# Row sums of the last batch's softmax as products with ones on TensorE

**Trace summary.** One profiled execution on the slowest core, in us unless ns is written; L12 is line 12 of the kernel. 1 busy time (PEld: TensorE's weight loads), 2 busy tenths in 40 slices (PEclk: granted clock), 3 DMA queues, 4 the chain that ended last, 5 costly groups with the idle time before them and its releaser, 6 DMA issues.

```text
span 1133.3 us, 22539 instructions
## 1 busy us (share of the span) xinstructions
PE 1077.9 (95%) x8122; PEld 844.0 (74%) x8122; DVE 896.8 (79%) x2716; ACT 853.8 (75%) x1559; POOL 49.5 (4%) x41
## 2 busy tenths in 40 slices
PE   6989999999999999999999999999999998978895
PEld 4868768877788777887788777887778876755653
DVE  3967678887898779887798769887798776877985
ACT  1381488678976889678887789768895798868895
POOL 0000100010000100001000100000000100001000
PEclk9999999999999999999999999999999998999998
DMA  6010120003000110102101030102101020002000
GB/s 215 1 38 1 36 58 1 1 1 85 1 20 10 43 43 1 29 1 56 29 1 29 1 84 2 29 2 51 35 2 29 1 57 10 4 26 65 2 11 20
DMA packets 37565, 32.19 MB, mean 28 GB/s; under 512 B 3664, under 2 KB 30288, under 8 KB 37456
## 3 DMA queue, kind: packets, MB, share of 16 engines
q1 hardware_dynamic: 37456, 30.75, 9.9%
HBM read 13.96 MB, written 4.19 MB: 16 GB/s over the span
## 4 chain that ended last, share of the span: by engine, by line
PE 84%; ACT 6%; DVE 6%; issue 3%; DMA 0%; POOL 0%; SPq 0%; DVEq 0%; POOLq 0%; ACTq 0%
PE px L463 19%; PE pturn L566 17%; PE px L511 10%; PE po L587 9%; PE pscore L556 8%; PE px L438 5%; PE px L431 3%; PE px L537 2%; PE px L481 2%; DVE sm L1169 2%; ACT sm L884 2%; ACT pt L893 2%; PE px L473 1%; PE px L545 1%; PE px L491 1%
## 5 line engine op out<-in xcount | busy, mean ns | idle before, releaser
L1169 DVE CUSTOM_DVE_ANT_0 sm<-pscore,mask 128x512 f32<-128x512 f32 x512 | 332.7, 688 | 99.1 <-PE pscore L556 64.3
L893 ACT ACTIVATE pt<-pturn 128x512 f32<-128x512 f32 x473 | 257.2, 599 | 148.6 <-PE pturn L566 118.6
L884 ACT ACTIVATE sm<-sm,nb 128x1024 f32<-128x1024 f32 x256 | 296.1, 1157 | 12.7 <-DVE nb L1173 12.3
L566 PE MATMUL pturn<-ident,sm 128*128 128x128 f32 x2048 | 269.2, 275 | 14.9 <-ACT pt L893 10.8
L566 PEld LDWEIGHTS pturn<-ident,sm 128*128 128x128 f32 x2048 | 236.5, 141 | 53.2 <-issue 26.5
L463 PE MATMUL px<-hx,pw 128*128 128x257 f32 x1024 | 239.3, 382 | 1.8 <-DVE pw L1033 1.8
L463 PEld LDWEIGHTS px<-hx,pw 128*128 128x128 f32 x1024 | 190.5, 191 | 31.9 <-issue 4.9
L556 PE MATMUL pscore<-kst,qst 96*128 96x512 f16 x512 | 157.2, 382 | 6.3 <-DVE mx L1169 5.3
L511 PEld LDWEIGHTS px<-h2x,pw 128*128 128x128 f32 x1024 | 124.0, 193 | 9.2 <-issue 2.5
L511 PE MATMUL px<-h2x,pw 128*128 128x129 f32 x1024 | 127.8, 277 | 0.8 <-DVE pw L1060 0.4
L587 PE MATMUL po<-pt,vs 128*32 128x256 f32 x1920 | 114.5, 382 | 0.0
(11 more groups left out here) (132 smaller groups left out, 1108.9 us busy)
## 6 DMA issues: line engine op xcount, KB each, us to landing
el<-in_x SPq DMA_DIRECT2D x8, 512.0 KB, 4.3
pt<-in_adj SPq DMA_DIRECT2D x1, 4096.0 KB, 14.8
xin<-in_x SPq DMA_DIRECT2D x8, 512.0 KB, 4.4
qst<-xin SPq DMA_DIRECT2D x32, 128.0 KB, 2.7
kst<-rrep SPq DMA_DIRECT2D x32, 128.0 KB, 2.6
out_y<-on SPq DMA_DIRECT2D x15, 256.0 KB, 2.5
qst<-xin SPq DMA_DIRECT2D x32, 64.0 KB, 2.2
kst<-rrep SPq DMA_DIRECT2D x32, 64.0 KB, 2.0
```

Source lines behind the costliest of these rows:

```text
L566: last = nc.tensor.transpose(pturn[:, jt * P:(jt + 1) * P], sm[:, n % NS, jt * P:(jt + 1) * P], ident[:, :])
L884: nc.scalar.activation(sm[:, n % NS, :], sm[:, n % NS, :], ACT.Exp, bias=nb[:, n:n + 1], scale=SCALE, accum_out=den[:, n:n + 1]).then_inc( ...
L893: nc.scalar.activation(dst[:, columns], pturn[:, columns], ACT.Copy).then_inc(side.sem, 1)
L1169: nc.vector.tensor_tensor_reduce(out=sm[:, n % NS, columns], in0=pscore[:, columns], in1=mask[:, n // H, columns], scale=1.0, scalar=LEAST ...
```

**Old kernel.**

- time, median of 3 runs: 1132.82 us (1132.05 to 1135.31)
- profiled execution, its own time: 1134.99 us
- profiled execution, span: 1133.3 us
- PE busy: 1077.9 us, 95%
- DVE busy: 896.8 us, 79%
- ACT busy: 853.8 us, 75%
- PEld (weight loads) busy: 844.0 us, 74%
- mean granted TensorE clock: 0.99 of full speed

**Task.**

```python
# 8 graphs of 1024 nodes, 128 features; adj (1024, 1024), symmetric with a diagonal
def gat(inp, mask, W, a):                    # one graph attention layer
    h = inp @ W
    e = leaky_relu((h @ a[:F])[:, :, None] + (h @ a[F:])[:, None, :], 0.2)
    e = where(mask > 0, e, -9e15)            # or no mask
    return elu(softmax(e, axis=2) @ h)

def L0(x, adj):
    out = relu(x @ mlp1_w + mlp1_b)
    out = elu(gat(relu(out), None, W_fc, a_fc)) + out
    out = relu(out @ mlp2_w + mlp2_b)
    return relu(elu(gat(relu(out), adj, W_hand, a_hand)) + out)

def L1(x, adj):                              # attention, 4 heads of 32
    q, k, v = (heads(x @ w.T + b) for w, b in ((wq, bq), (wk, bk), (wv, bv)))
    scores = where(adj == 0, -inf, q @ k.T / sqrt(32))
    return merge(softmax(scores) @ v) @ wo.T + bo

x = layernorm(x + L0(x, adj))
x = layernorm(x + L1(x, adj))
```

**Patch.** In the last batch ACT's exponential leaves no row sum. After each tile's products with the values, TensorE multiplies the same turned exponentials by a 128x32 stationary operand of ones, which adds the sums, already turned and spread over the 32 rows of the head, in a bank of `px`. DVE clamps them, takes their reciprocal into `on` and multiplies `po` by it. The last batch's places `den` and `rdn` become empty, and the other places of the last two batches are other ones.

```diff
--- before.py
+++ after.py
@@ -67,33 +67,33 @@
         "right_by_dve": (),
     },
     -2: {
-        "xT": (-3,), "r1": (-2, -1), "h": (0, 0, 1, 1, 2, 3, 3, 4), "top1": (5,), "rows1": (6,), "factors1": (7,),
-        "weights": (8, 9, 9, 9, 11, 12, 12, 13, 13, 14, 14, 14, 14, 15, 17, 17),
-        "att1": (8, (1, 0, 1, 1, 2, 4, 9, 2, 9, 10, 2, 0, 0, 9, 4, 4, 6)), "elu": (21, 23, 25), "z": (23, 26),
-        "r2": (25, 28), "h2": (29, 29), "top2": (30,), "factors2": (30,), "over": (31, 32, 33, 34, 34, 34, 35, 37),
-        "att2": (37, (6, 1, 20, 12, 7, 7, 0, 11)), "min": (45,), "elu2": (44, 45), "residual1": (47, 48),
-        "variance": (50,), "norm1": (51,), "x1T": (51,), "q": (52,), "k": (53,), "v": (59,), "den": (18, 33),
-        "rdn": (22, 37), "mul": (23, 38), "proj": (27, 42), "ln2": (29, 44), "norm2": (33, 47),
-        "products": ((6, 2), (6, 2), (8,), (6, 2)), "turn_first": (0, 1, 2, 4, 6, 7, 9, 22, 24, 27, 28, 29),
-        "exp_first": (0, 1, 2, 3, 6, 8, 11, 18, 20, 22, 23, 26, 30),
-        "max_late": (0, 1, 4, 5, 9, 18, 20, 21, 22, 24, 25, 26), "scores_late": (13, 19, 24, 25, 26),
+        "xT": (-3,), "r1": (-2, -1), "h": (0, 0, 1, 2, 2, 3, 4, 4), "top1": (5,), "rows1": (6,), "factors1": (7,),
+        "weights": (8, 9, 9, 10, 11, 12, 12, 12, 13, 14, 14, 14, 15, 15, 16, 18),
+        "att1": (11, (3, 0, 7, 6, 2, 13, 8, 2, 0, 6, 3, 2, 4, 8)), "elu": (20, 23, 25), "z": (23, 26),
+        "r2": (25, 28), "h2": (29, 29), "top2": (30,), "factors2": (30,), "over": (31, 32, 33, 34, 34, 35, 35, 37),
+        "att2": (36, (1, 5, 16, 12, 10, 4, 4, 4, 8)), "min": (45,), "elu2": (45, 45), "residual1": (46, 48),
+        "variance": (49,), "norm1": (51,), "x1T": (51,), "q": (52,), "k": (53,), "v": (59,), "den": (18, 33),
+        "rdn": (21, 36), "mul": (23, 39), "proj": (28, 40), "ln2": (29, 44), "norm2": (33, 48),
+        "products": ((8,), (6, 2), (8,), (5, 3)),
+        "turn_first": (0, 1, 2, 3, 4, 7, 8, 9, 13, 15, 19, 21, 23, 24, 26, 31),
+        "exp_first": (0, 1, 3, 6, 8, 11, 13, 15, 18, 19, 20, 21, 22, 23, 26, 30),
+        "max_late": (0, 1, 5, 9, 13, 21, 22, 24, 25, 26), "scores_late": (9, 12, 13, 14, 16, 18, 24, 26, 30),
         "right_by_dve": (),
     },
     -1: {
-        "xT": (-3,), "r1": (-2, -1), "h": (0, 0, 1, 1, 2, 2, 3, 4), "top1": (5,), "rows1": (6,), "factors1": (8,),
-        "weights": (10, 10, 10, 10, 11, 12, 12, 12, 13, 13, 13, 14, 14, 16, 17, 18),
-        "att1": (10, (3, 0, 1, 11, 2, 4, 9, 3, 6, 3, 1, 2, 5, 3, 11)), "elu": (20, 23, 25), "z": (24, 26),
+        "xT": (-3,), "r1": (-2, -1), "h": (0, 0, 0, 1, 2, 2, 3, 4), "top1": (5,), "rows1": (6,), "factors1": (8,),
+        "weights": (9, 10, 10, 10, 10, 11, 12, 12, 13, 13, 13, 13, 14, 18, 18, 19),
+        "att1": (10, (1, 1, 2, 8, 6, 2, 7, 8, 3, 2, 1, 8, 4, 0, 11)), "elu": (19, 22, 25), "z": (24, 26),
         "r2": (25, 28), "h2": (29, 30), "top2": (31,), "factors2": (31,), "over": (31, 32, 34, 34, 34, 35, 35, 35),
-        "att2": (32, (1, 0, 0, 3, 5, 0, 5, 14, 8, 4, 8, 1, 15)), "min": (45,), "elu2": (45, 46),
-        "residual1": (47, 48), "variance": (49,), "norm1": (50,), "x1T": (51,), "q": (52,), "k": (53,), "v": (60,),
-        "den": (20, 29, 30), "rdn": (21, 30, 34), "mul": (22, 30, 35), "proj": (24, 32, 35), "ln2": (25, 32, 40),
-        "norm2": (27, 35, 41),
-        "products": ((2, 0, 1, 0, 2, 0, 1, 2), (1, 1, 1, 1, 1, 2, 1), (4, 0, 2, 1, 1), (5, 3)),
-        "turn_first": (0, 1, 2, 4, 6, 8, 10, 14, 15, 17, 26, 27, 29),
-        "exp_first": (1, 4, 5, 6, 7, 8, 9, 11, 13, 15, 17, 19, 21, 22, 23, 26, 30),
-        "max_late": (1, 4, 7, 11, 16, 19, 21, 22, 23, 25, 26, 27, 28, 29, 30, 31),
-        "scores_late": (2, 3, 4, 5, 14, 15, 20, 21, 23, 25, 27, 28, 30),
-        "right_by_dve": (3, 4, 6, 7, 8, 14, 16, 17, 20, 27, 28),
+        "att2": (35, (3, 4, 5, 7, 18, 3, 2, 7, 5, 10)), "min": (45,), "elu2": (45, 46), "residual1": (47, 48),
+        "variance": (49,), "norm1": (50,), "x1T": (51,), "q": (53,), "k": (52,), "v": (60,), "den": (), "rdn": (),
+        "mul": (23, 31, 35), "proj": (24, 32, 40), "ln2": (26, 33, 40), "norm2": (28, 41, 45),
+        "products": ((2, 1, 0, 2, 0, 1, 1, 0, 1), (2, 1, 1, 0, 1, 2, 1), (1, 1, 0, 4, 1, 1), (6, 0, 0, 1, 0, 0, 1)),
+        "turn_first": (0, 11, 14, 15, 17, 27, 30),
+        "exp_first": (0, 1, 3, 5, 7, 10, 12, 13, 18, 20, 23, 26, 27, 28),
+        "max_late": (1, 4, 5, 7, 9, 10, 12, 14, 16, 19, 21, 22, 25, 28, 29, 30, 31),
+        "scores_late": (1, 2, 3, 4, 5, 6, 9, 10, 12, 15, 22, 25, 26, 27, 29),
+        "right_by_dve": (0, 1, 3, 4, 7, 15, 16, 17, 19, 21, 27, 29, 31),
     },
 }
 
@@ -201,6 +201,10 @@
 
     def ln2_before(b, i):
         return sum(end - first + LN2_MORE for first, end in parts(b)[:i])
+
+    def sums_by_products(b):
+
+        return b == B - 1
 
     def in_weights(b, p):
 
@@ -318,7 +322,7 @@
         f_att1, f_zT, f_r2, f_h2 = fill("att1", NT), fill("zT", FK * NC), fill("r2", NC), fill("h2", NT // 2)
         f_hm, f_r2n, f_att2 = fill("hm", 1), fill("r2n", NC), fill("att2", NT // 2)
         f_x1T, f_qk, f_v = fill("x1T", NC), [fill("q", NC), fill("k", NC)], fill("v", NC)
-        f_rdn, f_proj = fill("rdn", 2), fill("proj", 2)
+        f_rdn, f_proj, f_sum = fill("rdn", 2), fill("proj", 2), fill("sum", 0)
 
         s_xin, s_xh = signal("s_xin", 16), signal("s_xh", 16)
         s_f2top = [signal("s_f2top1"), signal("s_f2top2")]
@@ -577,6 +581,8 @@
                     if p == TC // 2:
                         after(pe, s_oT, b, 1)
                 columns = slice(2 * p % TC * P, (2 * p % TC + 2) * P)
+                if sums_by_products(b) and first == 0 and p % 2 == 0:
+                    room(f_sum, b, p // 2)
                 for jt in range(first, end):
                     for h in range(H):
                         of_j = slice(jt * P, (jt + 1) * P)
@@ -586,6 +592,16 @@
                             turned = pt[:, buffer_of(b, p, h)[0], :, of_j]
                         last = nc.tensor.matmul(po[h * HD:(h + 1) * HD, columns], vs[:, jt, h * HD:(h + 1) * HD], turned,
                                                 start=(jt == 0), stop=(jt == NT - 1), tile_position=(0, h * HD))
+                    if sums_by_products(b):
+                        for h in range(H):
+                            turned = (pw[:, 2 * h:2 * h + 2, of_j] if in_weights(b, p) else
+                                      pt[:, buffer_of(b, p, h)[0], :, of_j])
+                            last = nc.tensor.matmul(px[bank_of[f_sum, b, p // 2]][h * HD:(h + 1) * HD, columns],
+                                                    hx[:, 0, GW:GW + 1].to_broadcast([P, HD]), turned, start=(jt == 0),
+                                                    stop=(jt == NT - 1), tile_position=(0, h * HD))
+                if sums_by_products(b) and first < end == NT and p % 2 == 1:
+                    opened.remove((f_sum, b, p // 2))
+                    held.append((f_sum, b, p // 2))
                 if first < end == NT:
                     last.then_inc(s_pv.sem, 1)
 
@@ -881,8 +897,9 @@
                 if n == UNITS // 2:
                     after(act, s_dnr, b - 1, 4)
                 after(act, s_nb, b, n + 1)
+                accumulated = {} if sums_by_products(b) else {"accum_out": den[:, n:n + 1]}
                 nc.scalar.activation(sm[:, n % NS, :], sm[:, n % NS, :], ACT.Exp, bias=nb[:, n:n + 1], scale=SCALE,
-                                     accum_out=den[:, n:n + 1]).then_inc(s_den.sem, 1)
+                                     **accumulated).then_inc(s_den.sem, 1)
 
             def keep_turned(b, n):
                 dst = turned_place(act, b, n)
@@ -1192,13 +1209,29 @@
                                       rdn[:, units].rearrange("p (t h) -> p t h", h=H).unsqueeze(3)
                                       .to_broadcast([P, end - first, H, HD])).then_inc(s_dnr.sem, 1)
 
+            def reciprocals(b, i):
+                c = min(i, 1)
+                _, places, columns = in_half(b, i)
+                part = on[:, places, :].rearrange("p t f -> p (t f)")
+                after(dve, s_out, 0, 16 * (2 * b + c))
+                nc.vector.tensor_scalar(part, bank(f_sum, b, c)[:, columns], TINY, None,
+                                        ALU.max).then_inc(s_dnr.sem, 1)
+                after(dve, s_dnr, b, 2 * i + 1)
+                nc.vector.reciprocal(part, part).then_inc(s_dnr.sem, 1)
+                after(dve, s_dnr, b, 2 * i + 2)
+                if i != 1:
+                    dve.sem_inc(f_sum.done.sem, 1)
+
             def divided(b, i):
                 if i == 0:
                     after(dve, f_proj.full, b - 1, 2)
                 else:
                     after(dve, f_proj.full, b, 1)
                 after(dve, s_pv, b, parts(b)[i][1] // 2)
-                after(dve, f_rdn.done, b, i + 1)
+                if sums_by_products(b):
+                    reciprocals(b, i)
+                else:
```

(1 more changed line is left out.)

**Forecast.** The prediction saw the last attention's chain of waits mostly in DVE's masked maximum and TensorE's turns, products and scores, with little on ACT. It summed 4 + 5.5 - 5 = +4.5 us to 1137.3 us, predicting 1137, range 1126 to 1146.

**Effect.** Slower: a run takes 1.6% more time than it did.

The change makes the kernel slower: 1151.44 us median (1150.19 to 1153.13) against 1133.35 us for the kernel before on the same chip, a ratio of 1.0159 with a 95% interval of 1.0137 to 1.0182, so about 18 us. The profiled execution took 1150.31 us, its span is 1148.7 us. The times of all kernels are medians of fast runs: of the four executions of the kernel with one eighth of the products with ones, one took 1420.2 us at a granted clock of 0.75, and with it that kernel's median would be 1143.03 us instead of 1142.27.

A forecast was written before the change was run, and what follows sets the result against it.

The forecast's parts named there:

- the 5 us taken back for the new places: From 950 to 1020 us, new places may fill holes where TensorE idled 11.5 of 70 us: -5 us.
- the 4 us for the body: Last batch's attention before its end: added products with ones, little of the removed ACT time on the chain: +4 us.
- ACT's reads: Last batch: 32 accumulator reads removed from ACT, 198 ns each, 6.3 us, little of it on the chain of waits.
- The products in the body: Last attention: 256 new records, 14 to 17 us of TensorE, into a stage with 6.5 us idle and some slack.
- The reciprocal in the body: Last attention before its end: no separate time booked; reciprocals were priced, at 6 ns a column, only before the last division.
- The end: After the last turn: products with ones, then maximum and reciprocal of 128x256 before the last division, exposed: +5.5 us.
- +3.5 us for the products with ones: At the end: twins of the last pair's products lengthen the path after the last turn by about 3.5 us.
- +2 us for clamp and reciprocal: Before the last division: maximum and reciprocal over 256 columns, the reciprocal some 1.7 us, together about 2 us.

**Why the direction was right and the size wrong.**

The kernel took 1151.4 us where 1137 were forecast, in a range from 1126 to 1146. The direction was right, and the added work was its reason. Two terms of the sum failed: the 5 us taken back for the new places, where they cost 2, and the 4 us for the body, which cost 12. The largest part of the latter that the prediction left out is the reciprocal of 512 columns, 4.8 us.

**The main cause** is the work that the change adds, the products with ones on TensorE and the reciprocals on DVE, on a path that TensorE already carried. With one eighth of the products with ones the kernel took 1142.3 us instead of 1151.4, with the reciprocals cut to 8 columns 1145.2, and with both cuts 1135.0. The new places with ACT's sums took 1134.6. By the ratios to the kernel before, which set the chips apart, the whole change costs 16.0 us over the new places alone. Seven eighths of the products are 8.6 of them, the reciprocals 5.9, and both cuts together take off 16.8, all of it within the intervals. The new places alone cost about 2 us.

**ACT's reads were of little worth: held in the changed kernel.** The prediction put the 6.3 us of accumulator reads at nothing, because the exponential's line had only 2.9% of the chain of waits of that stage. With the reads put back into the changed kernel the ratio to the kernel before went from 1.0159 to 1.0166, within the intervals. ACT's 55.0 busy us of 60 did not mean that it set the pace. But with the added work nearly gone a little comes to light: with both cuts units 8 to 24 (of 32, counted from 0) took 35.5 us, against 36.5 with ACT's sums in the same places, although two column tiles of products with ones, 0.9 us, were left in. So nothing at all is a little too low for the kernel without the added work; 1 to 2 us is an estimate from these two stages.

**The products in the body: mis-sized.** The prediction booked +4 us for the whole body (all of the last attention but its end), on the ground that 6.5 us of idle time and some slack would hold most of 14 to 17 us. The body, from the last batch's first masked maximum to its last, took 85.7 us instead of 75.4, and 73.8 with the new places alone, so the change's work costs it 12 us. From unit 8 to unit 24, where no reciprocal stands, the products cost 5.3 us (40.8 us, and 35.5 with one eighth of them). The work of one column tile takes 0.43 us, as the products with the values and those with ones in turn show, each eight records:

```profile
1131.28 0.64 PE L599 MATMUL px<-pw,hx 128*32 128x256 f32 x8
1131.71 0.64 PE L593 MATMUL po<-pw,vs 128*32 128x256 f32 x8
1132.14 0.64 PE L599 MATMUL px<-pw,hx 128*32 128x256 f32 x8
```

The trace has 15 such tiles from unit 8 to unit 24, 6.5 us of work, and 2 with one eighth of the products. So 13 tiles were cut, 5.6 us, and 5.3 came back. From unit 24 to the last, unit 31, with the reciprocals short, cutting 7 tiles, 3.0 us, gave 3.0 back (20.1 to 17.1 us). So the products cost the body some 8 us by these two stages, nearly their own length. The idle time of a nearly full TensorE, added up over 60 us, was hardly usable for them: it lay in many waits, of which those for the copy of a turned tile were 0.9 us at the longest.

**The reciprocal in the body: left out.** The prediction worked out 6 ns a column from two tiny reciprocals, and the trace bears it out: 1.75 us for 256 columns and 3.35 us for 512. But it used that price at the end only, for the last part of two row tiles, and put the other parts at nothing without a reason. The first part has four row tiles and 512 columns, and its reciprocal stands in DVE's order ahead of a masked maximum on which TensorE, and behind it ACT, depend. It held TensorE for 3.8 us, and the granted clock then averaged 0.64 over the next 4.75 us, so eight turns took 1.91 us instead of 1.04. With short reciprocals units 24 to 31 took 20.1 us instead of 24.9, so this one instruction, the only reciprocal in these units, cost 4.8 us where its own length is 3.35. The Trainium skill, "VectorE: DVE Perf Modes", section "Walkthrough: the 8-slice pipeline in each mode", says that the reciprocal is an iterative divide with a repeat count of 8. The trace fits an operation of many steps: (3353 - 1753) / 256 = 6.25 ns a column against (691 - 420) / 256 = 1.06 ns for the clamp beside it, 5.9 times.

**The end: about right.** The prediction had +3.5 us for the products with ones beside the last pair's products and +2 us for clamp and reciprocal. From the last unit's masked maximum to the end the kernel took 23.7 us instead of 19.1, +4.6. The cuts take 2.6 us (seven eighths of the products) and 1.6 us (reciprocals) off it. One reading was off: the old denominators were not all hidden. In the kernel before, their turn on TensorE (0.44 us) and ACT's copy (0.38 us) stood between the last product and the last multiplication, 1.35 us from start to start. It is 2.8 us now, so the clamp and reciprocal add 1.5 us there and not 2.

**The new places: wrong sign.** The prediction took back 5 us, on the hope that other places would fill the holes in TensorE before the last attention. With ACT's sums the new places took 1134.6 us, 1.0018 times the time before (1.0002 to 1.0033), 2 us more. They lost 3.9 us between the first units of the last two batches and gave 2.3 back in the last attention. In the stage where they lost, TensorE did the same 825 matmuls, and the granted clock was at the lower of its two levels for 17.0 us instead of 10.2. The Trainium skill, "TensorE: Matmul & The Clock Gate", section "Terms", puts the penalty of a throttled stretch at its length times the share of pulses withheld. By that the 6.8 us more, at a clock of 0.50, are 3.4 us, and the trace agrees in size only: in the six profiled executions with these places the stage took 2.6 to 3.9 us more than before, and the one of them that was at the lower level for 20.5 us took 3.2 us more. That the clock is most of this loss is argued, as no run holds it fixed. Where the new places served the products, they did help: in the old places the last attention took 113.5 us, in the new 109.4. In the total, 1151.8 us with the old places and 1151.4 with the new, that gain and the loss ahead of it cancel. So with the added work too the new places gave nothing, where 5 us were forecast.

Put together, 12 for the body (4 forecast), 5.3 for the end against the new places alone (5.5 forecast), and 2 for the places (-5 forecast) make 19, and the time rose by 18. The places are 7 us off and the body 8, of which 4.8 are the reciprocal of 512 columns.

**What to carry to other kernels.**

Moving work off an engine that is 92% busy need not gain anything. Ask what share that work has of the chain of waits: here the exponential had 2.9%, while the turns, products and scores of the engine that took the work over had 41% of the chain and, with the products with ones, 70% after the change. When an operation on a few columns of statistics (a reciprocal of 16 columns here) becomes one on the whole spread matrix (512 columns), price its dearest instruction at its real width, for every part of the work and not for the last alone, and ask which instruction stands behind it in that engine's order. A stall of the matrix engine can cost the slower clock after it beside its length: here 4.8 us for an instruction of 3.35. And new places are a term with a sign of its own: here they moved the idle time and filled none of it.

**What the runs showed of the hardware.**

- A reciprocal of f32 on DVE costs 6.25 ns a column: 203 ns for 8 columns, 1753 for 256, 3353 for 512. The clamp of the same tiles out of PSUM took 420 and 691 ns.
- Products of 32 columns in four column groups that alternate, eight records each, between two PSUM banks kept the same pace, 0.43 us for eight records, with the values as the stationary operand and with a broadcast column of ones; sixteen records took 1.07 us both with the values alone, in the kernel before, and half with ones, so the change of bank and operand had no price.
- After a stretch with 1.97 us of TensorE in 5.5 us the clock fell to the lower of its two levels, 1.2 GHz, for a part of the next 4.75 us (mean 0.64) in the changed kernel. After the same 3.78 us wait it was at the lower level for 3.4 us there and for 6.8 us with an eighth of the products. It didn't fall after the 0.63 us wait in the kernel with short reciprocals.
